# The local transformer's steps of all five queues written out singly, in place of a loop over slots

### Which function is being tuned?

```python
def _L0_attn_ref(x, Wq, Wk, Wv, Wo, bo, rel_pos_bias):        # H=16 heads of 64, T=512
    q, k, v = (heads(x @ W) for W in (Wq, Wk, Wv))
    logits = (q @ k.T + causal + _pos_bias(rel_pos_bias, T)) / dh
    return merge(softmax(logits) @ v) @ Wo + bo

def _layer(x, wqkv, qs, ksc, wo, lg, lb, w1, b1, w2, b2):     # 8 heads of 64, window 64
    q, k, v = split(shift_token(x) @ wqkv)
    q, k = rotary_xpos(l2norm(q) * qs, l2norm(k) * ksc)
    x = x + local_attention(q, k, v) @ wo
    h = layernorm(shift_token(x)) * lg + lb
    a, g = split(h @ w1 + b1)                                  # 341 + 341 columns
    return x + (a * gelu(g)) @ w2 + b2

def _L0_ffn_ref(x, ...):
    for l in range(2):
        x = _layer(x, ...)
    return x

x = L0_attn_x                                                  # (16, 512, 128) float32
xn = _layernorm(x)
return x + _L0_attn_ref(xn, ...) + _L0_ffn_ref(xn, ...)
```

### Which lines change?

The same steps are called on every engine with the same arithmetic and the same waits inside each. Only their order in the queues differs. The loops of all five `run()` lists are gone, and each list names every step once. The steps of the first tiles that stand among the last causal slots are placed anew: TensorE, ScalarE and VectorE hold more of them (up to the input of tile 3), while GpSimd's rotations and roots of tile 0 go to the head of its `run()` and two products of layer 1's rotary table come ahead of the last causal probabilities. From tile 11 on the written lists differ in exchanges of neighbours.

```diff
--- before.py
+++ after.py
@@ -363,15 +363,14 @@
                     nc.gpsimd.tensor_tensor((wq_lo, wk_lo)[n][:, lo:hi], raw_of(n, lo, hi),
                                             (wq_hi, wk_hi)[n][:, lo:hi].bitcast(F32), ALU.subtract).then_inc(s_wlo[n], 1)
 
-            run, (norms, rotate_k, rotate_q) = transformer_gpsimd(nc, pool, c, w)
+            run, () = transformer_gpsimd(nc, pool, c, w)
 
             def local(b, p, place):
 
-                here = (p, place) if b == B else None
-                if here == (0, 4):
-                    rotate_q(0)
-                    norms(0)
-                    rotate_k(0)
+                here = (b, p, place)
+                if here == (2, 0, 0):
+                    prepare_attention(nc, pool, w, 1, 0)
+                    prepare_attention(nc, pool, w, 1, 1)
 
             scale_of(0)
             far(0)
@@ -454,25 +453,23 @@
 
             def local(b, p, place):
 
-                here = (p, place) if b == B else None
-                if here == (0, 2):
+                here = (b, p, place)
+                if here == (2, 0, 0):
                     input_high(0)
-                elif here == (0, 3):
+                elif here == (2, 0, 3):
                     square_q(0)
-                elif here == (0, 5):
+                elif here == (2, 0, 5):
                     square_k(0)
-                elif here == (0, 7):
+                elif here == (2, 1, 2):
                     input_high(1)
-                elif here == (1, 3):
+                elif here == (2, 1, 3):
                     square_q(1)
+                elif here == (2, 1, 5):
+                    q_T_out(0)
+                elif here == (2, 1, 7):
                     square_k(1)
-                elif here == (1, 5):
+                    input_high(2)
                     k_T_out(0)
-                elif here == (1, 7):
-                    q_T_out(0)
-                elif here == (3, 8):
-                    input_high(2)
-                    square_q(2)
 
             weight_high(0, 0)
             weight_high(1, 0)
@@ -604,36 +601,42 @@
 
             def local(b, p, place):
 
-                here = (p, place) if b == B else None
-                if here == (0, 1):
+                here = (b, p, place)
+                if here == (2, 0, 0):
                     input_low(0)
-                elif here == (0, 5):
+                elif here == (2, 0, 3):
+                    sum_q(0)
+                elif here == (2, 1, 1):
                     rotary_products_q(0)
-                elif here == (1, 1):
-                    sum_q(0)
+                    rotary_products_k(0)
                     sum_k(0)
+                elif here == (2, 1, 3):
                     clip(0)
-                    rotary_products_k(0)
                     input_low(1)
-                elif here == (1, 3):
+                elif here == (2, 1, 5):
                     values_out(0)
-                elif here == (1, 5):
+                    rotary_products_q(1)
                     normalise_k(0)
-                    rotary_products_q(1)
-                elif here == (2, 5):
+                elif here == (2, 2, 5):
                     sum_q(1)
+                    rotary_products_k(1)
                     sum_k(1)
                     clip(1)
-                    rotary_products_k(1)
                     input_low(2)
                     maxima(0)
+                    values_out(1)
                     rotary_products_q(2)
-                elif here == (3, 5):
+                elif here == (2, 3, 5):
                     normalise_k(1)
-                    values_out(1)
-                elif here == (3, 7):
+                    rotary_products_k(2)
+                    sum_q(2)
+                    inverse_even(0)
+                    sum_k(2)
+                    values_out(2)
+                    clip(2)
+                    input_low(3)
                     probs_odd(0)
-                    inverse_even(0)
+                    maxima(1)
 
             nc.vector.memset(ext[:, P + NREL:EXT], NEG).then_inc(s_ext, 2)
             dve.wait_ge(s_rel, 16)
@@ -775,32 +778,32 @@
 
             def local(b, p, place):
 
-                here = (p, place) if b == B else None
-                if here == (0, 1):
+                here = (b, p, place)
+                if here == (2, 0, 0):
                     input_T(0)
-                elif here == (0, 2):
+                elif here == (2, 0, 2):
                     project_q(0)
-                elif here == (0, 5):
+                elif here == (2, 0, 5):
                     project_k(0)
-                elif here == (1, 0):
+                elif here == (2, 1, 1):
                     input_T(1)
-                elif here == (1, 2):
                     project_v(0)
-                elif here == (1, 3):
+                elif here == (2, 1, 3):
+                    project_q(1)
+                elif here == (2, 1, 5):
                     q_T(0)
-                    project_q(1)
-                elif here == (1, 5):
+                elif here == (2, 1, 7):
                     project_k(1)
-                elif here == (1, 7):
+                    input_T(2)
                     k_T(0)
-                elif here == (2, 4):
-                    input_T(2)
+                elif here == (2, 2, 4):
                     scores(0)
                     project_q(2)
-                elif here == (3, 4):
                     project_v(1)
-                elif here == (3, 8):
                     q_T(1)
+                elif here == (2, 3, 4):
+                    project_k(2)
+                    input_T(3)
 
             def keep_busy(n, ps=bank[2]):
 
@@ -1248,28 +1251,45 @@
 
     w["done_with"]["scores"](sp)
     load_attention_weights(sp, d, w, 1, 0)
-    for s in range(8):
-        mlp_row(pair(s - 5))
-        mlp_load(pair(s - 4))
-        shifted_0(tile(s + 1, 1))
-        shifted_1(tile(s - 1, 0))
-        shifted_0(tile(s + 2, 0))
-        store(pair(s - 5))
-        values_before(tile(s - 3, 1))
-        values_before(tile(s - 2, 0))
-        shifted_1(tile(s - 1, 1))
+    shifted_0(4)
+    shifted_0(5)
+    values_before(0)
+    shifted_0(6)
+    values_before(1)
+    values_before(2)
+    values_before(3)
+    shifted_0(7)
+    mlp_load(0)
+    mlp_row(0)
...
@@ -1366,51 +1386,85 @@
             nc.gpsimd.memset(w["Hh"][:, :, 2, :], 1.0).then_inc(w["s_fill"], 1)
 
     def run():
-        for s in range(15):
-            rotate_q(tile(s - 9, 1))
-            if s == 5:
-                fill(2)
...
+        rotate_q(0)
+        rotate_k(0)
+        norms(0)
+        fill(0)
+        fill(1)
+        rotate_k(1)
+        rotate_q(1)
+        norms(1)
+        prepare_mlp(nc, pool, w, 0, 0)
+        fill(2)
+        rotate_q(2)
+        probs_even(0)
+        norms(2)
+        rotate_k(2)
+        probs_even(1)
+        rotate_k(3)
+        rotate_q(3)
+        norms(3)
+        fill(3)
+        prepare_mlp(nc, pool, w, 0, 1)
+        rotate_q(4)
+        probs_even(2)
+        rotate_k(4)
+        norms(4)
+        scale(0)
+        probs_even(3)
+        rotate_q(5)
+        rotate_k(5)
+        low(0)
+        norms(5)
+        probs_even(4)
+        prepare_attention(nc, pool, w, 1, 2)
+        rotate_q(6)
+        norms(6)
+        rotate_k(6)
+        scale(1)
...
@@ -1558,96 +1612,178 @@
                              bias=w["b1"][0:CH[j], l, 3 + j:4 + j]).then_inc(mlp["gelu"], 1)
 
     def run():
-        for s in range(9):
-            weighed_out(tile(s - 5, 0))
...
+        square_q(2)
+        exps_odd(0)
+        square_k(2)
+        exps_even(0)
+        k_T_out(1)
+        q_T_out(1)
+        input_high(3)
+        square_q(3)
+        probs_out_even(0)
+        probs_out_odd(0)
+        exps_even(1)
+        square_k(3)
+        input_high(4)
+        exps_odd(1)
+        q_T_out(2)
+        square_q(4)
+        k_T_out(2)
+        weighed_out(0)
+        square_k(4)
+        input_high(5)
+        probs_out_even(1)
+        probs_out_odd(1)
+        exps_odd(2)
+        weighed_out(1)
...
@@ -1866,108 +2002,198 @@
         nc.vector.tensor_tensor(a, bank[second_bank(p)][:, 0:2 * D].rearrange("p (t d) -> p t d", d=D), a, ALU.add).then_inc(mlp["x_out"], 1)
 
     def run():
-        for s in range(7):
-            sum_k(tile(s - 2, 1))
...
+        rotary_products_q(3)
+        sum_q(3)
+        inverse_even(1)
+        normalise_k(2)
+        input_low(4)
+        rotary_products_k(3)
+        sum_k(3)
+        values_out(3)
+        rotary_products_q(4)
+        clip(3)
+        probs_odd(1)
+        maxima(2)
+        input_low(5)
+        add(0)
+        normalise_k(3)
+        sum_k(4)
+        rotary_products_k(4)
+        sum_q(4)
+        add(1)
+        inverse_even(2)
+        clip(4)
+        values_out(4)
+        probs_odd(2)
+        maxima(3)
+        rotary_products_q(5)
+        statistics(0)
+        probs_odd(3)
+        normalise_k(4)
```

(393 more changed lines are left out.)

264 lines of the change are left out of this document (79 added, 185 removed).

### What did one profiled run look like?

How to read it: one execution, slowest core, us unless ns; L and a number is a source line. 1 busy time by engine, 2 the same in 40 slices (tenths; PEclk the granted TensorE clock), 3 DMA queues, 4 the chain that set the end, 5 groups by cost and what they waited for, 6 DMA issues and landing times.

```text
span 358.9 us, 9553 instructions; the slowest of 8 cores (356.2 to 358.9 us)
## 1 busy us (share of the span) xinstructions
PE 337.3 (94%) x3190; PEld 262.3 (73%) x3190; DVE 263.7 (73%) x697; ACT 285.5 (80%) x810; POOL 236.6 (66%) x311
## 2 busy tenths in 40 slices
PE   7899999999999999988998889999999999999996
PEld 7677676777777776655766678777877787787995
DVE  3566876666667656676888978989888988897453
ACT  2389878888888878887468869899898989998852
POOL 1289864483575544547988887978789676876412
PEclk9999999999999999999999999999999999999999
DMA  3896400000000071010004011021020301210101
GB/s 68 166 245 171 135 1 2 3 0 2 1 2 1 2 185 30 3 59 9 9 9 98 0 31 32 17 56 26 18 54 16 73 17 31 63 29 20 47 15 31
DMA packets 24476, 15.93 MB, mean 44 GB/s; under 512 B 13087, under 2 KB 21611, under 8 KB 24427
## 3 DMA queue, kind: packets, MB, share of 16 engines
q1 hardware_dynamic: 24251, 15.25, 18.4%
q10 hardware_dynamic: 176, 0.07, 0.1%
HBM read 9.13 MB, written 0.55 MB: 27 GB/s over the span
## 4 chain that ended last, share of the span: by engine, by line
PE 55%; POOL 10%; issue 8%; DVE 8%; ACT 8%; DMA 7%; SPq 3%; DVEq 0%; POOLq 0%; ACTq 0%
PE banks L843 8%; PE banks L865 8%; PE banks L891 8%; POOL f_causal_L L1295 3%; PE banks L748 3%; POOL f_rn L1315 3%; PE banks L750 3%; PE banks L749 3%; PE banks L2143 3%; DMA f_hs<-xf 3%; ACT f_L L1493 3%; DMA f_causal_L<-in_L_attn_Wv 3%; PE banks L2102 2%; PE banks L2253 2%; PE banks L2109 2%
## 5 line engine op out<-in xcount | busy, mean ns | idle before, releaser
L394 POOL TENSOR_SCALAR f_causal_L<-f_causal_L,rinv 128x128 f32<-128x128 f32 (+3 forms) x128 | 65.3, 533 | 55.6 <-DVE rinv L694 55.6
L500 ACT ACTIVATE f_causal_L<-f_causal_L,nmax 128x256 f32<-128x256 f32 (+3 forms) x128 | 71.5, 561 | 18.6 <-DVE nmax L676 18.4
L676 DVE CUSTOM_DVE_ANT_0 f_causal_L<-banks,f_rows 128x256 f32<-128x256 f32 (+3 forms) x128 | 58.0, 480 | 21.9 <-PE banks L843 19.9
L1493 ACT ACTIVATE f_L<-banks,f_nmax,f_rn 128x128 f32<-128x128 f32 x128 | 57.5, 470 | 2.4 <-DVE f_nmax L1766 2.3
L1295 POOL TENSOR_TENSOR f_causal_L<-f_rows 128x256 f32<-128x256 f32 x64 | 52.2, 841 | 3.4 <-DVE f_rows L1688 2.9
L1315 POOL TENSOR_TENSOR f_rn<-f_ssq,f_mhalf 128x16 f32<-128x16 f32 x16 | 46.7, 2916 | 10.0 <-DVE f_ssq L1740 9.7
L865 PE MATMUL banks<-ident,f_causal_L 128*128 128x128 f32 x320 | 46.5, 277 | 2.0 <-DVE causal_PT L263 1.7
L865 PEld LDWEIGHTS banks<-ident,f_causal_L 128*128 128x128 f32 x320 | 36.7, 141 | 13.5 <-issue 5.4
L891 PE MATMUL banks<-causal_PT,v 128*64 128x512 f32 (+3 forms) x256 | 38.0, 439 | 0.0
L891 PEld LDWEIGHTS banks<-causal_PT,v 128*64 128x64 f32 x256 | 15.9, 136 | 20.1 <-issue 19.7
L263 ACT ACTIVATE causal_PT<-banks 128x512 f32<-128x512 f32 x48 | 28.3, 590 | 0.4 <-PE banks L865 0.3
(11 more groups left out here) (197 smaller groups left out, 918.9 us busy)
## 6 DMA issues: line engine op xcount, KB each, us to landing
f_causal_L<-f_causal_L SPq DMA_DIRECT2D x28, 128.0 KB, 2.3
f_rows<-bias_rows SPq DMA_DIRECT2D x3, 512.0 KB, 13.0
f_w_raw<-in_L_ffn_wqkv SPq DMA_DIRECT2D x1, 768.0 KB, 5.8
f_rows<-in_L_ffn_wqkv SPq DMA_DIRECT2D x1, 768.0 KB, 6.6
f_w<-in_L_ffn_w SPq DMA_DIRECT2D x2, 341.0 KB
f_acc<-in_L_attn_x SPq DMA_DIRECT2D x2, 256.0 KB, 7.6
f_rows<-bias_rows SPq DMA_DIRECT2D x2, 256.0 KB, 8.6
f_causal_L<-in_L_attn_Wv SPq DMA_DIRECT2D x2, 256.0 KB, 9.7
```

Source lines behind the costliest of these rows:

```text
L394: nc.gpsimd.tensor_scalar(t, t, rinv[:, h % RING, a, i:i + 1], 1.0, ALU.mult, ALU.mult).then_inc(s_N, 1)
L500: nc.scalar.activation(t, t, ACT.Exp, bias=nmax[:, ep % RING, a, i:i + 1], scale=-1.0, accum_out=rsum[:, ep % RING, a, i:i + 1]).then_inc( ...
L676: nc.vector.tensor_tensor_reduce(out=L[:, p % RING, a, LOFF[i]:LOFF[i] + (i + 1) * P], in0=ps_s[a][i], in1=bias_tab[:, 2 * p + a, T - (i + ...
L1493: nc.scalar.activation(L[:, r, a, k, :], ps_s[a][:, k * P:k * P + P], ACT.Exp, bias=nmax[:, r, a, k:k + 1], scale=rn[:, r, 2 * k + a:2 * k ...
```

### How fast was the old version?

| | |
|---|---|
| measured times, us | 360.4, 362.36, 392.79; median 362.36 |
| time of the profiled execution | 360.73 us |
| its span on the slowest core | 358.9 us (cores from 356.2 to 358.9) |
| busy share PE, ACT, DVE, POOL | 94%, 80%, 73%, 66% |
| chain that ended last, by engine | PE 55%, POOL 10%, issue 8%, DVE 8%, ACT 8%, DMA 7% |

### Did it help?

About level: a run takes 0.43% more time than it did.

| | before | after |
|---|---|---|
| median time, 16 runs each, us | 359.81 | 361.23 |
| lowest | 358.91 | 360.4 |
| ratio after to before | | 1.0043, 95% interval 1.0027 to 1.0058 |
| span of the slowest core of the profiled run, us | 358.9 | 359.9 |
| busy PE, ACT, DVE, POOL, us | 337.3, 285.5, 263.7, 236.6 | 335.9, 284.2, 263.2, 231.9 |

Both traces hold 9553 instructions, and no engine was busy for longer. The medians are over all runs and the ratio over the undisturbed ones alone; 0.43% is about 1.5 us.

The account below looks back on a forecast made before the run. TensorE was taken as close to the bound in the local part, with only idle time to win: 1 us in the lead-in plus 1 us over six steady pairs, 2 us from 361.4 us, giving 359.4 us, range 355.3 to 363.6 us.

Parts of the forecast that it names:

- an exchange of neighbours can only win idle time: Whole kernel: the change adds and removes no arithmetic, only exchanges neighbours in the queues, so all it can win is idle time.
- TensorE is the bound, with some 4 us to win in the steady part: Local part: TensorE is close to being the bound; after the lead-in it idles about 0.6 us per 20 us, some 4 us.
- 1 us over the six steady pairs: Steady part, after the lead-in: later bubbles should close in part, counted as 1 us won over six pairs.
- the lead-in wins 1 us: From 160 to 220 us, where TensorE idles about 6.2 us: 1 us counted as won.
- The bubble of 1.12 us: TensorE's wait at 214.92 us, named as one of the later bubbles that should close in part.
- the table products fill GpSimd's idle time: Before the last causal probabilities: two table products, 1.44 us, move into the 2.35 us that GpSimd idles there.
- the root of tile 0 comes later: Lead-in: tile 0's reciprocal root, 2.92 us, follows both rotations, so its keys are normalised some 1.4 us later.
- the other side: Slower case: VectorE's local steps before the last causal accumulation block on tile 0's root; 364.3 us; slower by over 2%: 0.05.

### Why was the prediction wrong?

It forecast 2 us faster, 359.4 us, within 355.3 to 363.6 us. The time was 361.23 us against 359.81 us before, ratio 1.0043: inside the range, but moved the other way. That the range holds it says little, as it reaches some 4 us to either side of a forecast gain of 2 us. The start of the forecast, 361.4 us as the middle of two early runs, is also 1.6 us above the median of sixteen.

**The main cause.** The new order of the last part, behind tile 11's scores, opens waits between the queues that the old one did not have. The old order up to 297 us with the new last part took 360.73 us against 358.68 us before, ratio 1.0044, which is the whole loss; the new order up to 297 us with the old last part took 358.68 us, ratio 0.9994. From tile 12's scores to tile 15's, with the same steps on TensorE, the changed kernel needs 29.93 us where the old one needed 28.56 us (170.36 less 140.43, and 168.34 less 139.78, mean of eight cores). On core 0 TensorE's waits of 0.15 us or more between 300 and 334 us grew from one of 0.38 us to six of 2.17 us in all, and ScalarE's between 302 and 334 us from 2.46 to 4.35 us, mostly for transposed probabilities.

**That an exchange of neighbours can only win idle time.** This is the step that failed. The prediction took TensorE's idle time as a store from which an order can only draw, and behind the lead-in it had no term for waits that a new order opens. One exchange alone, tile 11's odd half of the probabilities ahead of the even one on four engines, in the otherwise old kernel, took 361.45 us against 359.51 us, ratio 1.0049, 1.55 us in the trace. With it TensorE waited 1.07 us before tile 13's query transposes, because the PSUM bank that they write was still held by tile 11's even half, which ScalarE copies out later in the new order; and ScalarE in turn waited 1.14 us for tile 15's input. The even half's product is made on GpSimd, whose rotations and roots of 2.91 us stand around it, while VectorE makes the odd one. In the changed kernel GpSimd's product came 6.02 us later, and the same wait for the bank is 0.39 us, one of its six.

**That TensorE is the bound, with some 4 us to win in the steady part.** TensorE's 19.41 busy us of the 20 us from 240 were read as the limit, with the rest as idle time to win. In the last pairs there was next to none: from 300 to 340 us TensorE was busy for 38.56 of 40 us on core 0, and up to 334 us only one wait, of 0.38 us, was 0.15 us or longer. ScalarE stood at 37.17 of 40 us there, and the two wait for each other in turn. After the change they are 37.67 and 35.41 us. Core 0, before and after, with the busy us of PE, PEld, DVE, ACT and POOL:

```profile
300.00:340.00 40.00, 38.56 (x486) 32.87 (x483) 30.47 (x69) 37.17 (x108) 26.29 (x25) 1.00 0.18 40
```

```profile
300.00:340.00 40.00, 37.67 (x468) 31.29 (x463) 28.39 (x63) 35.41 (x105) 26.60 (x25) 1.00 0.18 40
```

ScalarE works 1.76 us less in the same window, which is work put off to the next. So the term of "1 us over the six steady pairs" had the wrong sign: the new order up to 297 us won nothing by the end, and the last part lost. The Trainium skill, in "Perfetto Trace Analysis", section Identifying the Most-Contended Engine, says that matmul busy share is no good measure of how close TensorE is to its limit, while occupancy is one for ScalarE, VectorE and GpSimd; no run here tests it, as none changed the work of one engine alone, and in the window above both engines are busy for less, TensorE by 0.89 us and ScalarE by 1.76 us.

**That the lead-in wins 1 us.** Up to tile 4 it did. In the kernel before, two of the eight cores waited about 1 us longer than the others for one load, which took over 3.2 us there instead of 2.1 us. Against the six others, and counted from tile 0's input, tile 4's scores come 1.01 us earlier (1.27 us against all eight), and tile 0's input itself came 0.43 us earlier where both orders of the first tiles were measured together. The bubble of 1.12 us that the prediction wanted to close is such a late load. In the profiles, 5 of 24 cores with the old order of the first tiles show one, and none of 48 with the new order; whether the new order prevents it is not shown. But the lead was worth nothing at the end. At tile 11 it was 0.22 us against the same six cores, with 0.79 us of TensorE's work put off to behind that stamp, and with the old last part the new order ended 0.47 us behind them. Which steps between tile 4 and tile 12 use it up was not taken apart by a run.

**That the table products fill GpSimd's idle time.** Wrong: the call stands behind the wait for the reciprocals. GpSimd idled 2.46 us, then spent 1.43 us on the products, and only then made the last causal probabilities. The code showed it before any run. The Trainium skill, in "PSUM — Partial Sum Buffer", section Engine vs sequencer instructions, calls the queues of ScalarE, VectorE and GpSimd strict FIFO. The trace agrees: with the products placed behind the wait, none of them ran in the 2.46 us, though the load of their table had landed at 161.03 us.

**That the root of tile 0 comes later.** Right in kind: it follows both rotations, and tile 0's scores come 0.86 us later after its input (19.45 against 18.59 us). Tile 3 and 4 made up for it.

**That the other side would come from VectorE before the last causal accumulation.** It did not: among the waits of TensorE from 176 to 222 us none is for that accumulation any more, where 0.8 us was before. The loss came from a place that the prediction did not look at.

**What stays open.** The whole loss in run time is in the last part, and one exchange in it, in the old kernel, is enough to make one as large. But in the changed kernel that exchange can't be mended alone: put back on four engines it took 361.69 us (1.006), on two engines 364.72 us (1.0144). With the whole stretch up to tile 13's scores put back, those came 0.97 us earlier and the time was still 360.95 us (1.004), partly by a wait of 2.38 us where the lists meet. How the 2 us divide between the exchanges of the last part is not settled.

### What carries over to other kernels?

When five in-order queues are reordered, count what the new order makes each queue wait for, pair by pair, and not only the idle time that it could fill; look first at the last stretch, where a lost microsecond reaches the end, and not at the lead-in, whose gain may melt. In the exchange measured here it was the half that goes through GpSimd's longer chain that had to start first; and ask for every late step which shared bank it holds, since the next user of the bank waits too. Compare two orders only at stamps behind which both have done the same steps, and core by core. Orders are coupled: in the changed kernel the same step put back on two of four queues cost 3.98 us, and put back on all four it still cost 0.82 us, with the steps around it still in the new order.

### What was not expected of the hardware?

With the new order of the first tiles the stamps are very steady: from tile 0's input to tile 11's scores the six kernels that have it took 129.70 to 129.76 us as the mean of eight cores, though their causal parts ended at different stamps. The three kernels with the old order there took 129.95 to 130.30 us. They differ because in two of them 2 and 3 of the eight cores had a load of 3.0 to 3.4 us instead of 2.1 us, for which VectorE waited 0.8 to 1.2 us, and such a core stays 1.1 to 1.4 us behind to the end. Against the cores without it they too agree within 0.1 us (129.90 to 129.96 us). So differences of 0.1 us in the mean of the cores can be read from a single profile, once cores with such a load are set aside; the run times leave an interval of 0.13 to 0.3% to either side in all comparisons but the slowest one.
